# Similarity sums, normalised rows and value projection of a two-phase fusion kernel kept in SBUF, with small vector work moved to GpSimd

### What is the reference?

```python
h = concat(patches @ W_tok.T + b, txt)                  # (32, 164, 256): 36 image and 128 text tokens
h = h + causal_attention(layernorm(h))                  # one head of 256
x = layernorm(h)
q, k, v = (x @ W_qkv).reshape(B, N, 3, 16, 16)          # 16 heads of 16
q_n  = q[:, 5:] / norm(q[:, 5:])                        # per head; the first 5 tokens are registers
sim  = (qg_n * q_n).sum(-1).mean(-1)                    # over heads: one number a token
sim  = (sim - sim.min()) / (sim.max() - sim.min())      # over all batches and tokens
pos  = sim > 0.9                                        # the class of a token
# tokens attend to the registers and to the keys of their own class; registers average both classes
out  = h + two_class_attention(q, k, v, pos) @ W_proj + b_proj
```

### What was edited?

The sums of a pair go from PSUM into one SBUF tile for all pairs, laid out as (row 32 r + head) for half a batch r. The normalised rows of a pair are copied by one DMA from SBUF to the place in SBUF where the pair's values will stand; the values overwrite them. Heads are summed by one matmul for each pair with a shifted 0/1 matrix. The values of pairs 12 and 0 are projected within phase 1. The output projection of a pair's first batch follows that batch. GpSimd negates the maxima and adds the registers.

```diff
+def rows_of_pair(vall, p):
+    return vall[:, bass.ds(p, 1), :, :].rearrange("p a r d -> p (a r d)").bitcast(F16)[:, 0:4 * KC * T].rearrange("p (i c t) -> p i c t", i=2, c=KC)
+def value_terms(pe, dst, x, b, t, w, wv2):
+    terms = [(i, j, c) for c in range(KC) for i, j in HALVES]
+    for m, (i, j, c) in enumerate(terms):
+        mm = pe.matmul(dst, x[:, i, c, b * T + t:b * T + t + w], wv2[:, j, c, :], start=(m == 0), stop=(m == len(terms) - 1), skip_group_check=True)
+    return mm
+def value_part(pe, x, wv2, part, first, tails):
+    if part < 2:
+        return value_terms(pe, first[:, part * D:(part + 1) * D], x, part, 0, P, wv2)
+    value_terms(pe, tails[0:GAP, 0:D], x, 0, P, GAP, wv2)
+    return value_terms(pe, tails[GAP:PT, 0:D], x, 1, P, TAIL, wv2)
...
@@ phase 1, SyncE @@
-            def store_sim(n, k, half):
-                sp.wait_ge(s["sim_evac"], n + 1)
-                sp.sem_inc(s["sp_turn"], 1)
-                for i in range(2):
-                    for b in range(2):
-                        at = GAP * b + 32 * (1 - i)
-                        sp.dma_start(scratch["sim"][i, bass.ds(half, 1), :, (k * 2 + b) * T:(k * 2 + b + 1) * T].rearrange("g h t -> (g h) t"), ss[k][at:at + H, :]).then_inc(st_s[k], 16)
-            def store_x2(n, k, half):
+            def keep_rows(n, k, half):
                 sp.wait_ge(s["x2t_lo"], 2 * n + 2)
-                sp.dma_start(scratch["x2"][:, :, bass.ds(n * 2 * T, 2 * T)],
-                             x2t[k][:, :, :, :].rearrange("p i c t -> p (i c) t")).then_inc(st_x[k], 16)
+                dst = rows_of_pair(vall, n)
+                if isinstance(n, int) and n == VORDER[0]:
+                    sp.wait_ge(s["e_done"], NE)
+                    dst = apart
+                sp.dma_start(dst, x2t[k][:, :, :, :]).then_inc(st_x[k], 16)
...
@@ phase 1, TensorE @@
                 for c in range(KC):
                     for m, (i, j) in enumerate(HALVES):
-                        for b in range(2):
-                            t = slice(b * T, (b + 1) * T)
-                            mm = pe.matmul(pR[GAP * b:GAP * b + 32, 0:T], wg[:, i, c, :], x2t[k][:, j, c, t],
+                        for r in range(4):
+                            t = slice(r // 2 * T + r % 2 * HT, r // 2 * T + r % 2 * HT + HT)
+                            mm = pe.matmul(pR[32 * r:32 * r + 32, 0:HT], wg[:, i, c, :], x2t[k][:, j, c, t],
                                            start=(c == 0 and m == 0), stop=(c == KC - 1 and m == 2), skip_group_check=True)
-                            if m == 0:
-                                pe.matmul(pR[GAP * b + 32:GAP * b + 64, 0:T], obp[:, 32 * c:32 * c + 32],
-                                          qsq[:, c, t], start=(c == 0), stop=(c == KC - 1), skip_group_check=True)
+                for c in range(KC):
+                    for r in range(4):
+                        t = slice(r // 2 * T + r % 2 * HT, r // 2 * T + r % 2 * HT + HT)
+                        mm = pe.matmul(pR[32 * r:32 * r + 32, HT:2 * HT], obp[:, 32 * c:32 * c + 32], qsq[:, c, t],
+                                       start=(c == 0), stop=(c == KC - 1), skip_group_check=True)
...
-                           (2, NPAIR, scores), (LASTV, 1, first_values), (4, NPAIR, simparts), (4, NPAIR, kcols),
-                           (2, NPAIR, vproj), (3, NPAIR, t2)], 0, *LOOP, NS, 2)
+                           (2, NPAIR, scores), (LASTV - 1, 1, first_values((0, 1))), (LASTV, 1, second_values), (4, NPAIR, simparts), (4, NPAIR, kcols),
+                           (2, NPAIR, vproj), (3, NPAIR, t2), (LASTV - 1, 1, first_values((2,)))], 0, *LOOP, NS, 2)
@@ phase 1, ScalarE @@
             def first_roots(n, k, half):
-                act.wait_ge(ld_sn[0], 32)
-                nc.scalar.activation(sn[:, 0, 0:2 * T], sn[:, 0, 0:2 * T], ACT.Sqrt).then_inc(nrm_ready, 1)
+                act.wait_ge(s["inverted"], NPAIR - 1)
+                nc.scalar.activation(parts_of_sim[:, 0:NPAIR - 1, 1, :], parts_of_sim[:, 0:NPAIR - 1, 1, :], ACT.Sqrt).then_inc(nrm_ready, 1)
...
@@ phase 1, VectorE @@
-            def first_reciprocals(n, k, half):
+            def inverses(first, count):
+                def emit(n, k, half):
+                    dve.wait_ge(s["sim_evac"], first + count)
+                    at = parts_of_sim[:, first:first + count, 1, :]
+                    dve.reciprocal(at, at).then_inc(s["inverted"], count)
+                return emit
+            def first_products(n, k, half):
                 dve.wait_ge(nrm_ready, 1)
-                dve.reciprocal(sn[:, 0, 0:2 * T], sn[:, 0, 0:2 * T]).then_inc(class_step, 1)
+                products(0, NPAIR - 1)
+            def products(first, end):
+                num, root = (parts_of_sim[:, first:end, i, :] for i in range(2))
+                dve.scalar_tensor_tensor(out=num, in0=num, scalar=1.0 / H / UP, in1=root, op0=ALU.mult, op1=ALU.mult).then_inc(class_step, 1)
...
-                            (3, NPAIR, norm2), (4, NPAIR, k_low), (0, NPAIR, stats1)],
+                            (3, NPAIR, norm2), (LASTV - 3, 1, inverses(0, 4)), (LASTV - 2, 1, inverses(4, 4)), (LASTV - 1, 1, inverses(8, 6)),
+                            (4, NPAIR, k_low), (0, NPAIR, stats1)],
                       0, 6, 16, NS, 2)
+            inverses(NPAIR - 1, 1)(0, 0, 0)
+            dve.wait_ge(nrm_ready, 2)
+            products(NPAIR - 1, NPAIR)
...
@@ phase 2, GpSimd @@
             def biased(n, k, half):
-                if k % 2 == 0:
+                if k % 2 == 1:
                     return
...
+            def negate(n, k, half):
+                pool.wait_ge(s["a_max"], NG * n + NG)
+                need(pool, s["mt_done"], n - 1)
+                pool.sem_inc(s["pool_turn"], 1)
+                pool.tensor_scalar(mh[k % 2][:, :].rearrange("p (u c g) -> p g c u", u=3, c=KC), mx[k % 2][:, :].rearrange("p (g c u) -> p g c u", u=3, c=KC),
+                                   -1.0, -CLASS, ALU.mult, ALU.max).then_inc(s["mh_ready"], 1)
+            def registers(n, k, half):
+                pool.wait_ge(s["of_copied"], n + 1)
+                pool.sem_inc(s["pool_turn"], 1)
+                o3 = of[k % 2][:, 0:KC * TQ].rearrange("p (c t) -> p c t", c=KC)
+                pool.tensor_tensor(o3[:, :, 0:REG], o3[:, :, 0:REG], o3[:, :, T:TQ], ALU.add).then_inc(s["of_ready"], 1)
+            run_steps(pool, [(1, B, values), (3, B, biased), (3, B, registers), (0, B, negate)], 0, *LOOP, NSTEP, 4)
...
@@ phase 2, TensorE @@
-            def similarity():
-                pe.wait_ge(class_step, 3)
-                pe.wait_ge(s1["sim_evac"], NPAIR)
-                for m in range(8):
-                    mm = pe.matmul(pX[0:HT, 0, 32 * (m % 2) + m // 2:32 * (m % 2) + 32:4], sn[:, 1, m * HT:(m + 1) * HT],
-                                   con[:, C_BB:C_BB + P:H], start=True, stop=True, skip_group_check=True)
-                mm.then_inc(sums_done, 1)
+            def similarity(first, end):
+                pe.wait_ge(class_step, 1 if end < NPAIR else 2)
+                for p in range(first, end):
+                    mm = pe.matmul(pX[0:4 * H, 0, 0:HT], spread[:, 30 - 2 * p:30 - 2 * p + 4 * H], parts_of_sim[:, p, 0, :],
+                                   start=(p == 0), stop=(p == NPAIR - 1), skip_group_check=True)
+                if end == NPAIR:
+                    mm.then_inc(sums_done, 1)
...
             pe.wait_ge(s1["k_lo"], NPAIR)
-            meanwhile = {3 * VSUMS: similarity, 3 * VSUMS + 1: turned, 3 * VSUMS + 4: extremes, 3 * VSUMS + 5: spread_range}
-            for m in range(3, 3 * VEARLY):
+            similarity(0, NPAIR - 1)
+            meanwhile = {3 * VSUMS: extremes, 3 * VSUMS + 2: spread_range}
+            for m in range(6, 3 * VEARLY):
+                if m == 3 * VSUMS - 2:
+                    similarity(NPAIR - 1, NPAIR)
...
             def project(part):
                 def emit(n, k, half):
-                    if k % 2 == 0:
+                    if k % 2 == (0 if part != 1 else 1):
                         return
-                    if part == 0:
+                    if part < 2:
                         pe.wait_ge(s["of_ready"], n + 1)
...
@@ phase 2, VectorE @@
-            between = {1: [(4, B, residual(False))], 3: [(3, B, denominators(0)), (3, B, norm(0)), (3, B, denominators(1)), (3, B, norm(1))],
-                       6: [(3, B, registers)], 7: [(0, B, negate), (3, B, residual(True))]}
+            between = {1: [(4, B, residual(0)), (4, B, residual(2))], 3: [(3, B, denominators(0)), (3, B, norm(0)), (3, B, denominators(1)), (3, B, norm(1))],
+                       7: [(3, B, residual(1))]}
```

More of the change, by code:

```diff
@@ L31 @@
 UP = 16.0
-NXC = 4
+VORDER = (12, *range(12), 13, 14, 15)
 HT = T // 2
@@ L110, in fusion_program @@
         bp = sb("bp", [P, D])
[L111 to L117, removed]
+        vall = sb("vall", [P, NPAIR, 3, D])
+        parts_of_sim = sb("parts_of_sim", [P, NPAIR, 2, HT])
+        spread = sb("spread", [P, 94])
```

(128 more changed lines are left out.)

71 lines of the change are left out of this document (27 added, 44 removed).

### Where does the old version spend its time?

One profiled execution on the slowest core, in us unless ns is written; L12 is line 12 of the kernel. 1 busy time (PEld: TensorE's weight loads), 2 busy tenths in 40 slices (PEclk: granted clock), 3 DMA queues, 4 the chain that ended last, 5 costly groups with the idle time before them and its releaser, 6 DMA issues.

```text
span 666.7 us, 23805 instructions
## 1 busy us (share of the span) xinstructions
PE 579.2 (87%) x8402; PEld 408.1 (61%) x8402; DVE 429.3 (64%) x1146; ACT 330.1 (50%) x795; POOL 119.5 (18%) x285
## 2 busy tenths in 40 slices
PE   5677899999999999614987899988999899999996
PEld 3565677777776776413765666656666666666664
DVE  0247778788878885411335777777777877777742
ACT  0015446545665556212225666555566655555563
POOL 3000211212121120001700122122112222122100
PEclk9978999999999999958898999999999999999999
DMA  7731168786877898978982222222222222222101
GB/s 226 215 114 30 50 119 129 114 127 115 147 122 128 110 115 143 139 78 122 184 148 52 64 85 87 77 68 85 72 77 71 67 85 84 66 72 85 44 11 42
DMA packets 100904, 66.11 MB, mean 99 GB/s; under 512 B 62352, under 2 KB 92176, under 8 KB 100856
## 3 DMA queue, kind: packets, MB, share of 16 engines
q1 hardware_dynamic: 94520, 61.43, 46.5%
q10 hardware_dynamic: 6336, 4.03, 3.0%
HBM read 36.24 MB, written 29.69 MB: 99 GB/s over the span
## 4 chain that ended last, share of the span: by engine, by line
PE 64%; DVE 10%; DMA 7%; issue 7%; SPq 6%; ACT 4%; POOL 1%; DVEq 1%; ACTq 0%; POOLq 0%
PE pO L1134 13%; PE pP L416 9%; PE pX L1191 8%; PE pB L1090 7%; PE pP L386 3%; PE pX L1155 3%; PE pS L416 3%; PE pX L1171 3%; DMA sim_parts<-ss 2%; PE pV L416 2%; PE pT L423 2%; DVE mx L1318 2%; PE pB L1032 2%; SPq L308 2%; PE pX L1162 2%
## 5 line engine op out<-in xcount | busy, mean ns | idle before, releaser
L1318 DVE TENSOR_REDUCE mx<-pA 128x3 f32<-128x492 f32 x256 | 161.6, 663 | 75.7 <-PE pA L1090 74.7
L1255 ACT ACTIVATE em<-pB 128x507 f32<-128x507 f32 x256 | 137.8, 589 | 40.9 <-PE pB L1090 40.6
L1134 PE MATMUL pO<-em,vm 128*32 128x169 f32 x2048 | 95.1, 315 | 1.8
L1090 PE MATMUL pB<-qs,ks 51*64 51x169 f16 (+1 forms) x1536 | 89.8, 241 | 6.8 <-DVE mx L1318 2.9
L1090 PE MATMUL pA<-ks,qs 50*64 50x164 f16 (+1 forms) x1536 | 87.6, 239 | 3.4 <-DMA ks<-class_rows 2.0
L1090 PEld LDWEIGHTS pB<-qs,ks 51*64 51x64 f16 (+1 forms) x1536 | 54.6, 103 | 42.5 <-issue 40.1
L1134 PEld LDWEIGHTS pO<-em,vm 128*32 128x32 f32 x2048 | 58.5, 110 | 27.5 <-issue 13.5
L416 PE MATMUL pP<-x2t,wqk 128*128 128x328 f16 x384 | 59.8, 306 | 3.8 <-DVE x2t L757 1.9
L1191 PE MATMUL pX<-wp,of 128*128 128x256 f32 (+2 forms) x256 | 53.1, 397 | 8.2 <-DVE of L1353 8.2
L1090 PEld LDWEIGHTS pA<-ks,qs 50*64 50x64 f16 (+1 forms) x1536 | 52.3, 104 | 5.7 <-issue 5.7
L416 PEld LDWEIGHTS pP<-x2t,wqk 128*128 128x128 f16 x384 | 35.7, 98 | 27.4 <-issue 7.7
(11 more groups left out here) (170 smaller groups left out, 975.9 us busy)
## 6 DMA issues: line engine op xcount, KB each, us to landing
q_stack<-qhl SPq DMA_DIRECT2D x96, 84.5 KB, 5.2
k_stack<-khl SPq DMA_DIRECT2D x96, 82.0 KB
qs<-q_stack SPq DMA_DIRECT2D x58, 132.0 KB
ks<-k_stack SPq DMA_DIRECT2D x58, 128.1 KB
x_split<-x2t SPq DMA_DIRECT2D x16, 328.0 KB, 8.2
out<-ot SPq DMA_DIRECT2D x16, 256.0 KB
xc<-x_split ACTq DMA_DIRECT2D x12, 328.0 KB, 5.4
xi<-xt SPq DMA_DIRECT2D x9, 384.0 KB, 4.4
```

The costliest lines, as they stand in the source:

```text
L1090: mm = pe.matmul(bank[c][GAP * m:GAP * m + w, u * rw:(u + 1) * rw], left[k][at:at + rows, slot * lw + c0:slot * lw + c0 + w], right[k][at: ...
L1134: mm = pe.matmul(pO[32 * q:32 * q + 32, turn // 2, (turn % 2) * TQ:(turn % 2 + 1) * TQ], vm[k][:, part * VP + 17 * h:part * VP + 17 * h + ...
L1255: nc.scalar.activation(em[:, i, :], pB[i % 2][:, 0:3 * TQ], ACT.Exp).then_inc(s["e_ready"], 1)
L1318: dve.tensor_reduce(mx[k % 2][:, 3 * first:3 * first + 3], pA[first % 2][:, 0:3 * T].rearrange("p (u t) -> p u t", t=T), AX_X, ALU.max).th ...
```

### How fast was the old version?

| | before |
|---|---|
| median of 3 runs | 669.41 us (667.66 to 669.88) |
| profiled execution | 668.8 us, span 666.7 us |
| TensorE busy | 579.2 us (87%) |
| VectorE busy | 429.3 us (64%) |
| ScalarE busy | 330.1 us (50%) |
| GpSimd busy | 119.5 us (18%) |
| mean granted TensorE clock | 0.966 |

### Faster or slower?

Change in run time: -4.2%.

| | before | after |
|---|---|---|
| median | 669.35 us (667.66 to 669.88, 4 runs) | 641.17 us (638.71 to 643.61, 4 runs) |
| ratio | | 0.9583, 95% interval 0.9543 to 0.9624 |
| profiled execution, span | 668.8 us, 666.7 us | 643.61 us, 641.8 us |
| first A logits to the end of the span | 328.3 us | 320.3 us |

The kernel is 28 us faster by the medians and 24.9 us by the two profiled spans (the profiled run of after is the slowest of its four). The spans split at the first A logits, 338.43 before and 321.54 after: 16.9 us come from what lies ahead of the attention, 8.0 us from the attention.

What follows compares the result with a forecast made beforehand. The prediction took phase 1 as bound by TensorE and the attention's start as held by DRAM round trips. From 669.4 us it took 25 for the passage, added 5 for matmuls and took 3 for the attention: 646 us, range 636 to 657.

Steps and rivals of the forecast that it cites:

- the main cause: Passage from phase 1 to attention: last pair's query columns wait behind the sums' DRAM round trip, TensorE standing still 15.19 us.
- what sets the start of the attention: End of the passage: TensorE free near 313, class chain and GpSimd's blanks done between 308 and 313, then attention begins.
- the passage: From phase 1 to the attention: both round trips go, so the attention begins about 25 us earlier.
- the class chain: Before the attention: class rows, still with a store of 6.42 us, should end between 308 and 313.
- The charge for the doubled matmuls, 5 us: Phase 1, block of similarity sums: 16 issues become 32 at half the columns, 0.3 us for each of 16 pairs.
- The attention, 3 us: Attention: negation and register addition on GpSimd and split projection win at most 6.4 us of register waits; 3 counted.
- The way to a slower kernel: Sums and attention: 43 ns more per issue (11 us), GpSimd delaying each batch 0.5 us (16 us), 671 us; slower chance 0.03.

### Why was the prediction right in sum and wrong in its terms?

The kernel was forecast at 646 us (636 to 657) and took 641.17 us, a ratio of 0.9583 (0.9543 to 0.9624). The direction and the main cause were right; three terms were mis-sized, and they cancelled in part, so it is partly luck that the sum came within 5 us of the time.

**The main cause.** In the kernel before, ScalarE's square root and VectorE's reciprocal of the first half of the similarity sums, and SyncE's load of them, stood ahead of the last pair's work in each engine's order, and they waited for the sums to go to DRAM and come back. The chain of waits of before has this, and its timeline GpSimd's first blank, which waits for the last K rows:

```profile
291.76 2.86 DMA va<-sim_parts
294.64 0.48 ACT va L629
295.15 2.20 DVE va L782
297.36 0.71 DVE qhl L647
...
313.77 0.64 POOL L894 MEMSET ks<- 32x656 f32 x1 [14.97 <-DMA k_stack<-khl]
```

TensorE stood still for 15.19 us, the last K rows landed at 313.7 us, and the attention began at 338.43. After the change the last K rows landed at 298.2 and the attention began at 321.54, 16.9 us earlier.

That the wait is the cause, and not the traffic, two runs show. With one such round trip put back into the changed kernel, though the data stayed in SBUF, the stall came back with 7.12 us, the attention began 7.05 us later, and the time was 650.41 us instead of 641.17. In the kernel before, with the same trips through DRAM but the work on the sums moved behind the last pair's in the three orders, the attention began at 325.40, and the time fell from 661.90 to 653.76 us on one chip. So order alone was worth 13.0 of the 16.9 us by the traces, 1.45 of which lie ahead of the reordered work; the times of that chip put it at 8.1 us (4.6 to 11.5). The rest, 3.9 us by the traces, goes with the data in SBUF: in the reordered kernel SyncE was free to store the class rows at 311.4 us, but stored them at 317.93, since the second half of the sums still had to come back and held TensorE for 10.94 us on the way to the classes. What the pair of values that moved into phase 1 adds to this was not separated. Between before and after the change one point moved, the landing of the last stores; from there to the first logits it took 24.7 us before and 23.4 us after.

**The step that failed: what sets the start of the attention.** The forecast counted 25 us for the passage: the last pair's sums (it speaks of the last query columns) near 283, value projections done near 313, class rows and blanks ready by 308 to 313. The first two were near: the sums came at 283.88 us instead of 296.39, and the projections ended at 310.5 (the forecast's own terms, 20 us from 290, give 310). VectorE had the classes ready at 297.4 us. But the attention began at 321.54 and not near 313. The store of the class rows was issued at 313.54, because in SyncE's order it stands behind rows that need GpSimd's blanks, and these wait for the last stores. TensorE then idled for 11.03 us. The forecast took the class chain as its own path and left out the order of the engine that issues its transfers: before the change SyncE was through with the blanks' issues at 328.0 us and VectorE with the classes at 328.5, so the trace of before showed only the later one as the releaser. With the class store moved to the front of SyncE's order the attention began at 317.68 and TensorE idled for 8.28 us; the time, 638.88 us, cannot be told from 641.17 within the intervals. So the place of the store explains less than half of the 8 us. What still stood between the last blank and the first logits in that run is ten issues of SyncE, from 305.7 to 312.5 us, and a load of class rows that took 3.49 us; the forecast counted none of these issues. The Trainium skill, in "DMA: Bandwidth & Descriptors", section "Anatomy of one DMA — SWDGE (gpsimd) path", says that any wait on a semaphore happens on the issuing sequencer and that the DMA engines only work off their queues. The trace agrees for SyncE: rows that were ready at 297.4 us did not move before their issue at 313.54, and over the 11 us of idle time the DMA engines moved 8 GB/s.

**The charge for the doubled matmuls, 5 us: nothing.** The block of sums was to grow by 0.3 us a pair, as 16 matmuls became 32 on half the columns. It took 0.69 us after and 0.75 us before, and the last pair but one reached its sums at 271.1 us instead of 271.8. The error was to charge by the issue: each f16 group of four now goes to four different column groups of the array, and its 24 matmuls with 82 columns took 0.41 us in all, about 17 ns each. At the rate of the matmuls behind them, which fill the array (12 with 328 columns in 1.84 us), 82 columns would take an estimated 38 ns. The Trainium skill, in "TensorEngine Tiling (Array Packing)", section "Key Properties", says that different tiles can run weight loads and matmuls in parallel. The trace agrees: 17 ns were taken where 38 would be due one after the other.

**The attention, 3 us: 8.** The forecast held it to at most the 6.4 us that TensorE waited for the register addition between 400 and 640 us. From the first A logits to the end it took 328.3 us before and 320.3 after. With GpSimd's two operations and the split projection undone it took 328.4 us and the kernel 650.40 us, so nearly all of it comes from these. With only the two operations back on VectorE the kernel took 645.64 us and a pair 18.38 us, between 18.72 with all undone and 18.07 after. The move to GpSimd was one half, and the wait for the register addition did go with it (8.2 us over the whole attention before, 6.9 with the two operations back on VectorE, 2.3 after). The other half, the split of the projection, was left out of the sum, because no wait in the trace stood for it. It shows as busy time of TensorE, 3.2 us less over 14 pairs, and 1.5 us less idle time; why it gives 0.34 us a pair stays open.

**The way to a slower kernel** (43 ns more for each matmul of the sums, and 0.5 us more for each batch behind GpSimd's answers) did not come: the 32 matmuls took 0.69 us in all, 22 ns each, and TensorE waited 2.3 us in all for GpSimd's register additions. The longest of these waits, 0.9 us, is above the 0.7 us of VectorE's, but it stands among the last batches.

In sum, -25 + 5 - 3 us was forecast, and by the spans it was -16.9 for all ahead of the attention, doubled matmuls and all, and -8.0 for the attention. The passage fell 8 us short; the charge that did not come and the larger gain in the attention made up 10 us.

### What carries over to other kernels?

When work with a long latency is given a place in the order of an engine, put it behind all that does not need it; here the wait for the sums was paid by everything behind it in ScalarE's order, and moving three items brought the attention forward by 13.0 us of the 16.9 that keeping the data in SBUF gave, and the time by 8.1. Before a stall is counted as gained in full, list for the new end of the path every chain that ends near it, the issue order of the DMA queue's engine included: a chain that was through 0.5 us ahead of the other showed no wait in the trace of before. Small tiles on different column groups are to be costed by what the block takes in the trace, not by counting issues.

### What did the runs show of the hardware?

TensorE's clock fell in the idle time ahead of the attention. Stretches of the kernel after, around the first logits (columns: busy time and instructions of each engine, granted clock, DMA share, GB/s):

```profile
310.50:321.50 11.00, 0.01 (x1) 0.00 (x0) 0.00 (x0) 0.87 (x2) 0.00 (x0) 0.62 0.09 8
321.50:327.00 5.50, 5.46 (x48) 3.61 (x48) 1.25 (x2) 0.16 (x1) 0.00 (x0) 0.51 0.32 60
327.00:340.00 13.00, 13.00 (x187) 9.42 (x175) 7.49 (x12) 4.46 (x11) 1.36 (x4) 1.00 0.31 51
```

After 11.03 us without matmuls the granted clock stood at 0.51, about the lower level of 1.2 GHz, for the next 5.5 us, and one pair's values took 4.57 us that take 2.49 at 2.4 GHz. So the idle time cost some 2 us more than itself; before, with 1.97 us of idle time, the same work behind the first logits took 2.49 us. The kernel before paid the like earlier in its passage: after a stall of 7.80 us the granted clock was 0.50 from 315.3 to 320.0 us, and a pair's values took 4.55 us.
